# A convolution done as projection, copy and diagonal taps on TensorE, with its pieces spread over the slots of a vision tower with a scan and experts

### Which function is being tuned?

```python
xz = jnp.einsum('btm,im->bti', x, W_in)
x_d, z = jnp.split(xz, 2, axis=-1)
xc = jnp.moveaxis(x_d, 1, 2)
xc = jnp.pad(xc, ((0, 0), (0, 0), (D_CONV - 1, 0)))          # D_CONV = 4
xc = conv_general_dilated(xc, conv_w, feature_group_count=512, ...)
x_d = silu(moveaxis(xc + conv_b[None, :, None], 1, 2))
...
group_scores = scores.reshape(T, 8, 4).sum(axis=-1)
_, top_groups = jax.lax.top_k(group_scores, 4)
```

### Which lines change?

The convolution of a tile is now made in two steps. `project_x` multiplies two blocks of channels by the plain input projection into F, ScalarE copies the result to a buffer `x_d` (`copy_x_d`), and `convolve` applies the four taps as matmuls with diagonal matrices on the shifted columns of that copy, and adds the bias. Of the 32 matmuls with taps of a tile, 8 of the projection and 16 with taps stand in their place. The set-up on VectorE makes 16 diagonal matrices instead of 8 scaled weight blocks, behind the first tokens, and the convolution's weights are loaded as one small tile instead of broadcast to all partitions. On TensorE the second half's pieces lie in slots 0, 4, 6 and 8, the tokens are added to the output projection in slot 0 instead of slots 2 and 3, and the second half of the patches moves from slot 12 to slot 13. On ScalarE the copy of B stands ahead of the table load in slot 12, and the routing weights move from slot 12 to slot 13. On VectorE `softplus_large` (the larger sum) stands ahead of `tokens` in slot 13, and the router's list of groups is completed by a memset in `gtop` instead of a copy to `glist`.

```diff
@@ -128,7 +128,9 @@
 
         tokw = carve(KF * DM).rearrange("p (k d) -> p k d", k=KF)
         patches = carve(KF * NP)
-        inw4 = carve(KM * TAPS * DI).rearrange("p (k a d) -> p k a d", k=KM, a=TAPS)
+        inw_x = carve(KM * DI).rearrange("p (k d) -> p k d", k=KM)
+        diag_w = carve(KI * TAPS * P).rearrange("p (c a d) -> p c a d", c=KI, a=TAPS)
+        x_d = carve(2 * N)
         xw = carve(KI * SPLIT).rearrange("p (c a r) -> p c a r", c=KI, a=3)
         dtw = carve(KI * P).rearrange("p (c d) -> p c d", c=KI)
         half_tanh, soft, small, series = (carve(KI * N) for _ in range(4))
...
@@ -383,12 +385,12 @@
         out_sent = [sem(f"out_sent{q}") for q in range(TOT)]
 
         EMBED_LOADS = [(posb[:], pos), (tokb[:], b_tok), (clsb[:], cls_tok)]
-        CONV_LOADS = [(inw_x, w_in_x), (convw, conv_w.broadcast_to([P, TAPS, DI])),
+        CONV_LOADS = [(inw_x, w_in_x), (convw[:], conv_w),
                       (bias, conv_b.broadcast_to([SPLIT, DI]))]
         MIXER_LOADS = [(inw_z[:], w_in_z), (alog[:], a_log), (xw_raw[:], w_x), (dpar[:], d_par), (dt_scale[:], w_dt),
                        (dt_bias[:], b_dt)]
         LATER_LOADS = [(outw[:], w_out), (gatew[:], gate_w), (sharedw[:], shared)]
-        CLEARED = 11
+        CLEARED = 10
         ROUTE = 12
         REFINE = 3
         ALLOC = 16
...
@@ -534,8 +536,7 @@
             nc.gpsimd.affine_select(out=before[:], in_=before[:], compare_op=ALU.is_gt, fill=0.0, base=0,
                                     pattern=[[1, P]], channel_multiplier=-1).then_inc(before_step, 1)
             nc.gpsimd.memset(filler[:], 0.0).then_inc(filler_step, 1)
-            for buf in (glist, gsum):
-                nc.gpsimd.memset(buf[:], -2.0).then_inc(cleared, 1)
+            nc.gpsimd.memset(gsum[:], -2.0).then_inc(cleared, 1)
             for buf in (seen[0], nblocks[0], past_sum, old_off, ends[0]):
                 nc.gpsimd.memset(buf[:], 0.0).then_inc(cleared, 1)
             nc.gpsimd.memset(past_weight[:], 1.0).then_inc(ints_step, 1)
...
@@ -735,25 +736,39 @@
                                           cut_patches(patches, n)[:, k, :], start=(k == 0), stop=(k == KF - 1))
                 mm.then_inc(tok_done, 1)
 
-            def convolve(n, c, k):
-                if c == 0 and k == 0:
+            def project_x(n, b):
+
+                if b == 0:
                     pe.wait_ge(h0_done, n + 1)
+                else:
+                    pe.wait_ge(x2_done, 2 * n + 1)
+                if n == 0:
+                    pe.wait_ge(conv_in, 16 * len(CONV_LOADS))
+                w = width(n)
+                for c in range(2):
+                    for k in range(KM):
+                        at = 2 * b + c
+                        mm = nc.tensor.matmul(F[:, c * w:(c + 1) * w].rearrange("p (a t) -> p a t", t=TOKENS), inw_x[:, k, at * P:(at + 1) * P],
+                                              h0[n % 3][:, k, 0:images(n), :], start=(k == 0), stop=(k == KM - 1))
+                mm.then_inc(x_d_done, 1)
+
+            def convolve(n, c):
+
+                if c % 2 == 0:
+                    pe.wait_ge(x_d_copied, 2 * n + c // 2 + 1)
                 if n == 0 and c == 0:
-                    pe.wait_ge(inw4_done, k + 1)
-                if c == 2 and k == 0:
-                    pe.wait_ge(x2_done, 2 * n + 1)
-                w = width(n)
-                to = F[:, (c % 2) * w:(c % 2 + 1) * w]
+                    pe.wait_ge(taps_done, 1)
+                w, at = width(n), c % 2
+                to = F[:, at * w:(at + 1) * w]
+                of = x_d[:, at * w:(at + 1) * w].rearrange("p (a t) -> p a t", t=TOKENS)
                 for back in range(TAPS):
-                    nc.tensor.matmul(to.rearrange("p (a t) -> p a t", t=TOKENS)[:, :, back:], inw4[:, k, TAPS - 1 - back, c * P:(c + 1) * P],
-                                     h0[n % 3][:, k, 0:images(n), 0:TOKENS - back], start=(k == 0 and back == 0), stop=False,
-                                     skip_group_check=True)
-                if k == KM - 1:
-                    if n == 0 and c == 0:
-                        pe.wait_ge(bias_split, 4)
-                        pe.wait_ge(one_rows_step, 4)
-                    nc.tensor.matmul(to, bias_rows[:, c * P:(c + 1) * P], one_rows[:, 0:w], start=False,
-                                     stop=True, skip_group_check=True).then_inc(conv_done, 1)
+                    nc.tensor.matmul(to.rearrange("p (a t) -> p a t", t=TOKENS)[:, :, back:], diag_w[:, c, TAPS - 1 - back, :],
+                                     of[:, :, 0:TOKENS - back], start=(back == 0), stop=False, skip_group_check=True)
+                if n == 0 and c == 0:
+                    pe.wait_ge(bias_split, 4)
+                    pe.wait_ge(one_rows_step, 4)
+                nc.tensor.matmul(to, bias_rows[:, c * P:(c + 1) * P], one_rows[:, 0:w], start=False,
+                                 stop=True, skip_group_check=True).then_inc(conv_done, 1)
 
             def project_dt(n):
                 pe.wait_ge(x2_done, 2 * n + 2)
...
@@ -828,15 +843,19 @@
                                           stop=(s == STATES - 1), skip_group_check=True)
                 mm.then_inc(y_added, 1)
 
+            def add_tokens(t):
+
+                h, a = half(t), images(t) // 2
+                pe.wait_ge(z2_done, 2 * t + 2)
+                for b in range(2):
+                    for m in range(KM):
+                        nc.tensor.matmul(K[0:h, b * DM + m * P:b * DM + (m + 1) * P],
+                                         h0[t % 3][:, m, b * a:(b + 1) * a, :].rearrange("p a t -> p (a t)"), ident[:],
+                                         start=True, stop=False, skip_group_check=True)
+
             def project_out(t, b):
-
-                h, a = half(t), images(t) // 2
-                if b == 0:
-                    pe.wait_ge(z2_done, 2 * t + 2)
+                h = half(t)
                 to = K[0:h, b * DM:(b + 1) * DM]
-                for m in range(KM):
-                    nc.tensor.matmul(to[:, m * P:(m + 1) * P], h0[t % 3][:, m, b * a:(b + 1) * a, :].rearrange("p a t -> p (a t)"), ident[:],
-                                     start=True, stop=False, skip_group_check=True)
                 if b == 0:
                     pe.wait_ge(gated_done, 2 * t + 2)
                     if t == 0:
...
@@ -902,22 +921,25 @@
                 t, n = i - 1, i + 1
                 back, mix, front = i >= 1, 0 <= i < TILES, n < TILES
                 if front and s == 0:
-                    for k in range(KM):
-                        convolve(n, 1, k)
+                    convolve(n, 1)
                 if i == TILES - 1 and s == 2:
                     add_x(i)
+                if back and s == 0:
+                    add_tokens(t)
                 if back and s in (2, 3):
                     project_out(t, s - 2)
-                if front and s in (4, 5):
-                    convolve(n, 2, s - 4)
+                if front and s == 4:
+                    project_x(n, 1)
+                if front and s == 6:
+                    convolve(n, 2)
                 if back and s == 6:
                     turn_h1(t)
                 if back and s == 7:
                     route(t)
                     if mix:
                         shared_gate_up(t)
-                if front and s in (7, 8):
-                    convolve(n, 3, s - 7)
+                if front and s == 8:
+                    convolve(n, 3)
                 if back and not mix and s == 8:
                     shared_gate_up(t)
                 if back and mix and s == 9:
...
@@ -931,18 +953,20 @@
                 if mix and s in (12, 14):
                     project_z(i, (s - 12) // 2)
                 if i + 2 < TILES:
-                    if s in (11, 12):
-                        project_patches(i + 2, s - 11)
-                    if s in (14, 15):
-                        convolve(i + 2, 0, s - 14)
+                    if s in (11, 13):
+                        project_patches(i + 2, (s - 11) // 2)
+                    if s == 14:
+                        project_x(i + 2, 0)
+                    if s == 15:
+                        convolve(i + 2, 0)
                 if 0 <= i < TILES - 1 and s == 13:
                     add_x(i)
 
             pe.wait_ge(ident_step, 2)
             for m in range(KM):
                 project_patches(0, m)
-            for k in range(KM):
-                convolve(0, 0, k)
+            project_x(0, 0)
+            convolve(0, 0)
             for i in range(-1, TILES + 1):
                 for s in range(STATES):
                     g = STATES * i + s
...
@@ -1017,6 +1041,12 @@
             nc.scalar.activation(aexp[:], alog[:], ACT.Exp).then_inc(aexp_done, 1)
             act.wait_ge(columns_done, 1)
             nc.scalar.activation(ln_small[:], small_col[:], ACT.Ln, bias=one_col[:]).then_inc(aexp_done, 1)
+
+            def copy_x_d(n, b):
```

(46 more changed lines are left out.)

### Where does the old version spend its time?

The page is one execution under the profiler, slowest core; times in us unless marked ns, Lnnn a source line. Parts: engine busy times, 40 slices in busy tenths (PEclk is TensorE's granted clock), DMA queues, the critical chain, the costliest instruction groups (busy, mean ns, idle before and its releaser), DMA issues.

```text
span 1136.8 us, 16973 instructions
## 1 busy us (share of the span) xinstructions
PE 987.1 (87%) x4739; PEld 755.5 (66%) x4739; DVE 935.5 (82%) x1813; ACT 672.6 (59%) x1780; POOL 793.6 (70%) x840
## 2 busy tenths in 40 slices
PE   5698889989898998989989897866699999999990
PEld 5686667767676766667767673534488888888880
DVE  4589999999999999999999999895244677777774
ACT  3575665756557575666756657541266666666661
POOL 2244577878888787888878888786501776767775
PEclk9999999999999999999999998878699999999995
DMA  5699300201111020110201010058465888889983
GB/s 187 219 326 325 114 24 23 62 15 59 38 47 55 19 82 15 54 42 31 75 14 59 14 49 28 28 214 351 147 183 176 256 263 262 261 261 273 268 260 108
DMA packets 104475, 150.28 MB, mean 132 GB/s; under 512 B 13983, under 2 KB 91231, under 8 KB 103999
## 3 DMA queue, kind: packets, MB, share of 16 engines
q1 hardware_dynamic: 87487, 107.39, 29.5%
q0 software_dynamic: 16896, 41.80, 12.7%
HBM read 72.32 MB, written 76.82 MB: 131 GB/s over the span
## 4 chain that ended last, share of the span: by engine, by line
DVE 30%; PE 29%; issue 17%; ACT 5%; POOL 5%; DMA 4%; SPq 2%; DVEq 0%; POOLq 0%; ACTq 0%
DVE arena L1371 17%; PE BC L983 11%; DMA mixer_own<-pool_dram 3%; DVE arena L1383 3%; PE F L734 3%; PE Y L977 3%; PE K L997 3%; PE F L997 3%; PE Y L827 2%; POOL arena L629 1%; PE D L989 1%; POOL pool_dram L617 1%; ACT arena L1039 1%; POOL gat L685 1%; PE K L790 1%
## 5 line engine op out<-in xcount | busy, mean ns | idle before, releaser
L1371 DVE TENSOR_TENSOR_SCAN arena<-D,arena 128x444 f32<-128x444 f32 (+1 forms) x352 | 350.6, 1036 | 10.9 <-ACT D L1088 8.8
L827 PE MATMUL Y<-arena,ident 128*128 128x444 f32 (+1 forms) x704 | 304.3, 560 | 1.6 <-DVE arena L1383 1.6
L685 POOL DMA_INDIRECT gat<-y_dram,slot_all x176 | 177.4, 1008 | 124.6 <-DMA y_dram<-mixer_own 67.9
L617 POOL DMA_INDIRECT pool_dram<-hrow,slot_of x176 | 175.8, 999 | 45.8 <-issue 38.1
L629 POOL TENSOR_TENSOR arena<-mixer_own,arena 128x888 f32<-128x888 f32 (+1 forms) x90 | 164.2, 1825 | 56.9 <-ACT arena L1076 56.0
L1088 ACT ACTIVATE D<-mixer_own,aneg 128x216 f32<-128x216 f32 (+1 forms) x384 | 148.3, 427 | 79.7 <-DVE arena L1371 76.6
L1383 DVE TENSOR_TENSOR arena<-arena,BC 128x888 f32<-128x888 f32 (+1 forms) x176 | 184.8, 1050 | 5.4
L983 PE MATMUL BC<-arena,xt 128*128 x716 | 186.6, 384 | 0.0
L629 POOL TENSOR_TENSOR arena<-arena 128x888 f32<-128x888 f32 x75 | 143.8, 1917 | 53.0 <-ACT arena L1076 51.3
L827 PEld LDWEIGHTS Y<-arena,ident 128*128 128x128 f32 x704 | 127.5, 200 | 73.0 <-issue 68.1
L1088 ACT ACTIVATE D<-arena,aneg 128x216 f32<-128x216 f32 x320 | 126.9, 437 | 64.8 <-DVE arena L1371 64.8
(11 more groups left out here) (230 smaller groups left out, 1569.8 us busy)
## 6 DMA issues: line engine op xcount, KB each, us to landing
mixer_own<-pool_dram SPq DMA_DIRECT2D x179, 144.0 KB
y_dram<-mixer_own SPq DMA_DIRECT2D x179, 128.0 KB
pool_dram<-filler SPq DMA_DIRECT2D x5, 4176.0 KB, 32.0
arena<-in_experts_dram SPq DMA_DIRECT2D x1, 7680.0 KB, 23.0
arena<-in_x_dram SPq DMA_DIRECT2D x10, 648.0 KB, 4.3
pool_dram<-filler SPq DMA_DIRECT2D x1, 4896.0 KB, 35.6
arena<-in_experts_dram SPq DMA_DIRECT2D x1, 4608.0 KB, 16.1
pool_dram<-hrow,slot_of POOLq DMA_INDIRECT x176, 2.7
```

The lines of the kernel that those rows point to most:

```text
L617: nc.gpsimd.indirect_dma_start(out=pool_rows, out_offset=bass.IndirectOffsetOnAxis(ap=slot_of[q][0:r, b, k:k + 1], axis=0), in_=hrow[q][0: ...
L685: nc.gpsimd.indirect_dma_start(out=gat[0:r, k, b, :], out_offset=None, in_=y_rows[0:(blocks_by(t) - k) * P, :], in_offset=bass.IndirectOff ...
L827: mm = nc.tensor.matmul(Y[j][:, 0:w], ident[:], read[g % 3][:, j * w:(j + 1) * w], start=(s == 0), stop=(s == STATES - 1), skip_group_chec ...
L1371: nc.vector.tensor_tensor_scan(state[g % 2][:, lo:hi], D[b][:, 0:hi - lo], drive[g % DRIVES][:, lo:hi], 0.0, ALU.mult, ALU.add).then_inc(s ...
```

### What were the times without the change?

| | before |
|---|---|
| median of 3 runs | 1138.83 us (1135.27 to 1141.03) |
| the profiled execution's own time | 1138.67 us |
| its span in the trace | 1136.8 us |
| mean granted TensorE clock | 0.949 of full speed |
| TensorE (PE) busy | 987.1 us, 87% |
| VectorE (DVE) busy | 935.5 us, 82% |
| GpSimd (POOL) busy | 793.6 us, 70% |
| ScalarE (ACT) busy | 672.6 us, 59% |

### What was predicted before the run?

VectorE was taken as the limit during the scan, busy 485.9 of 500 us, with its stalls setting the end. 1138.8 less 9 (tiles), 2.5 (start) and 0.5 (last tile) gave about 1127 us, range 1115 to 1139.

### Did it help?

Run time stayed within half a per cent, down by 0.34%.

| | before | after |
|---|---|---|
| median | 1139.70 us (1134.88 to 1145.06, 22 runs) | 1135.71 us (1132.15 to 1138.62, 22 runs) |
| ratio after to before, 95% interval | | 0.9966 (0.9955 to 0.9977) |
| the profiled execution's own time | 1138.67 us | 1135.04 us |
| its span in the trace | 1136.8 us | 1133.2 us |
| TensorE busy | 987.1 us | 964.0 us |

What follows compares the result with a forecast made beforehand.

Steps and rivals of the forecast that it cites:

- The memset saves 0.7 us a tile: Router's list of groups on VectorE: a memset of some 0.2 us replaces a 0.95 us copy, saving about 0.7 us a tile.
- The drive starts 2 us sooner, and the larger sum loses 0.6 us of its stall: Slots 12 and 13: the drive is over before the larger sum begins; of 1.2 us lost by the sum, 0.6 us counts.
- Fewer matmuls shorten no path, and cost none: TensorE in the scan: 8 projection and 16 tap matmuls for 32 shorten no path by themselves, as TensorE has work to spare.
- the strongest way to the other side: ScalarE's copy makes TensorE pause, lowering its clock at the tile's end: a microsecond a tile lost, about 1143 us; slower had 0.08.
- The start gives 2.5 us: Before the scan: a shorter set-up and fewer matmuls in the first convolution save about 2.5 us.
- the tokens added earlier: Last tile's chain: adding the tokens earlier helps by about 1 us at most; 0.5 us was counted.

### Why was the prediction too large: the tile lost in two slots what it won in a third?

The prediction was 1127 us, 12 us less than before; the change gave 4 us (1139.7 to 1135.7 us, ratio 0.9966 with an interval of 0.9955 to 0.9977). The way was right, the size was not, and three of its steps failed. That the way was right is owed to the start and to the part behind the tiles, and not to the scan, in which 9 of the 12 us were looked for. (A tile's turn has 16 slots, one for each state of the scan; the drive is GpSimd's product of 1.9 us for a coming state.)

The main cause: in the scan, where the prediction looked for 9 us, a tile did not become shorter at all. It took 68.05 us before and 68.26 after. Slot 8 lost 0.73 us, but slot 4 gained 0.47 because TensorE pauses and then runs at half its clock, and slot 13 gained 0.46 because the tokens stand behind a sum that cannot end sooner. With both put right (the tokens ahead of the sum, and the pause filled with repeated matmuls) the tile took 67.36 us, 0.7 us less than before where the prediction had 1.3, and the kernel 1128.25, a ratio of 0.9899 to the kernel before. The 4 us that were measured lie outside the middle tiles: 2.4 us are there when the second tile starts, 0.8 of them are given back by the first scan of the last tile, and 2.0 us appear behind that, in a part whose length varies among these traces (299.2 to 303.5 us from the first expert block to the last), so that they are not put down to a cause.

1. *The memset saves 0.7 us a tile.* This failed. The copy did stand still for 0.7 us while GpSimd's drive ran, and the memset takes 0.07 us. But the memset alone in the kernel before changed nothing (ratio 1.0007, 0.9987 to 1.0026): VectorE then met the next drives with the next small instructions of two SBUF inputs, the product `masked` went from 0.22 to 0.71 us and `wsel` from 0.53 to 0.71, and slots 9 to 11 took 0.46 us more; the rest went in slot 4, where in two of eight tiles the half clock fell on TensorE's add-up matmuls. In the changed kernel the copy put back in place of the memset made no difference either (0.9968 against 0.9966), and it took 0.2 us in these tiles. Slot 8 is shorter because in all tiles but the first of these its drive starts 3.0 to 3.4 us after the slot's first scan instead of 4.1, and is over when the copy or the memset comes; then the small instructions behind it run free too, and the 0.7 us are kept. That the drive's start decides was seen once more with a scatter of GpSimd moved into slot 5: the drive of slot 8 was back at 4.1 us in six of the eight tiles, and slots 9 to 11 took 13.84 us instead of 13.47. That it starts sooner because the convolution's piece left slot 7 is read from TensorE's order (eight tap matmuls of 1.6 us stood ahead of the rows that the drive needs, and now stand behind them), and was not tried alone. A stall on GpSimd is removed by moving GpSimd, not by taking away the instruction that happened to be caught.

2. *The drive starts 2 us sooner, and the larger sum loses 0.6 us of its stall.* This failed, with the sign the other way. Counted from the slot's first scan, the copy of B did come 1.9 us sooner, but it was not what the drive waited for: GpSimd does the routing's allocation and a scatter first, and the drive starts 0.03 us behind the scatter, before and after. So the sum ends 2.9 us after the drive's start, with the tokens ahead of it or behind it: it was 2.31 us long before and is 2.80 after. The tokens (0.66 us), which had filled the wait, came behind it. With the old order slot 13 fell from 7.77 to 7.30 us; with the scatter moved out of slot 12 the sum fell to 1.57 us and the slot to 6.67.

3. *Fewer matmuls shorten no path, and cost none.* The first half was right, the second failed, and the strongest way to the other side named it with the wrong place and price: a TensorE that pauses more is granted a lower clock, at a microsecond a tile. It was half of that, in slot 4 and not at the tile's end, and ScalarE's copy was not the reason, as slot 4 was back at its old length with the copy in place. TensorE stood still for 3.4 us, its granted clock behind that was 0.50, the lower of its two levels (1.2 GHz of 2.4), eight matmuls took 4.86 us instead of 3.16, and the scan waited 0.48 us at the end of the chain. This is so in six of the eight tiles; where the half clock came in slot 0 instead, slot 4 kept its 3.97 us. With the pause filled the clock stayed at 1.00 there, slot 4 fell from 4.44 to 3.97 us and the kernel to 1131.05 us (ratio to before 0.9923), though it does 3 us more work in every tile. Why the half clock came to lie in slot 2 is less sure: TensorE has 0.5 us less work in slot 0 than before, but with the memset alone, in the old convolution, it came there too, in two of the eight tiles.

4. *The start gives 2.5 us.* The amount was close, 2.4 us at the second tile, but not the way, so that the agreement is luck. The first scan comes 4.1 us later: the projection, copy and taps of the second half run at a granted clock of 0.58 (1.00 before), and the decays stand behind the next tile's copy. The first tile then makes up 6.6 us, of which 4.5 in slots 1 and 2, where TensorE is no longer held by 16 matmuls of the next tile at a time. In the traces the second tile starts at 95.1 and 97.5 us in the two kernels with the old convolution, and at 92.2 to 93.9 in the six with the new one, so that the size is known to a microsecond or two only.

What stays open: with the tokens put first the time fell by 1.6 us against the changed kernel, by two ratios whose intervals overlap, so that the gain of that repair alone is shown for the slot and not for the time. The 0.9 us that the changed kernel gains between its last scan and the first expert block, where the prediction had about 1 us at most for the tokens added earlier and counted 0.5, are not shown to be theirs: from the start of the last scan that stretch takes 32.2 and 32.8 us in the two traces with the old order and 31.2 to 32.4 in the six with the new one.

### What carries over to other kernels?

- When one engine stands still inside its instruction because another holds something that they share, price the other engine's timeline. Taking away the instruction that was caught moves the stall to the next one (0.7 us saved, 0.46 lost within three slots), and starting the holder sooner removes it.
- Ask of every start that is to come sooner what stands just ahead of it on its own engine. The drive here was given its input 1.9 us sooner and did not move, because a scatter stood in front of it.
- Work that waits for nothing goes into the wait, not behind it; and work taken from an engine that is not the limit can leave a pause that costs it its clock. Three microseconds of useless matmuls in that pause made this kernel faster, by 0.4% going by the two ratios.

### What did the runs show of the hardware?

VectorE and GpSimd stand in each other's way by kind of instruction. While a drive on GpSimd (1.9 us, two inputs in SBUF) ran, a copy of 8 numbers per row took 0.95 us, a sum of two SBUF inputs 2.80 us (1.14 in a tile where no drive ran), and a product of two SBUF inputs 0.71 us (0.22 free). The copy (0.2 us free) and the product ended within 0.1 us of the drive's end, the sum 0.95 us behind it. A memset in the midst of a drive took 0.07 us, and scans and products with one input in PSUM kept their lengths: in the changed kernel 1.06 to 1.08 us in the mean, with and without a drive at their start. The Trainium skill, SBUF — State Buffer, section "Who interferes with whom", has it that a VectorE instruction contends with GpSimd when it runs in a mode with two ports or has two SBUF inputs against a GpSimd instruction that reads SBUF, and that the one that comes second is blocked until the first has ended; these traces agree, with the durations above.

TensorE's granted clock fell behind its pause, not in it: 1.00 over the 3.4 us without a matmul, and 0.50 from 305.3 to 308.5 us, when it worked again. It did not fall behind every such pause: in one tile with the tokens put first, and in one with the scatter moved, a pause of 3.4 us was followed by the whole clock, and slot 4 took 3.97 us. The Trainium skill, TensorE: Matmul & The Clock Gate, section "What's actually happening", says that the clock has just two levels and that activity releases it; the rows agree, with 0.50 behind the pause and 1.00 where it was filled with matmuls.
